# Four reorderings in an adaptive-norm FFN kernel: b_turn and mix_b, be_hi and be_lo, x_high, and a_low

## The chip, the cores and the metric

The kernel runs on one core of a Trainium2 chip. The metric is the device time of one execution in microseconds; the median of three runs of the kernel before is 516.81 us (516.46 to 517.14). The core has a matrix engine (TensorE, PE), a vector engine (VectorE, DVE), an activation engine (ScalarE, ACT), a general engine (GpSimd, POOL) and a queue for transfers (SyncE, SP). Each engine works through its own instruction stream in order, and they meet only at semaphores.

## The reference

```
conv = conv1d(x, weight, groups=4, taps=9, pad=4)          # x: 64 x 64 x 1024, fp32
y    = conv + (cond @ c_weight.T)[:, :, None] + bias[:, None]
base = y @ kernel + ffn_bias                               # 1024 x 1024
A_b, B_b = gate[b] @ lora_A, gate[b] @ lora_B              # 8 values of b, rank 32
delta = (y @ A_b.T) @ B_b.T + (y @ A_s.T) @ B_s.T          # b = group of 8 samples
out  = x + base + delta
```

The output is fp32. The shared low-rank term (A_s, B_s) is the same for all b, so the kernel adds it to the matrix once; the term of b is computed for each b.

## The kernel before

**Precision.** All operands of the large products are split in two: a high part that ScalarE rounds (`*_hi`, an ACTIVATE with Copy) and a low part, the difference, that GpSimd (in the prologue in part VectorE) computes (`*_lo`). A product then is three matmuls: hi x hi, lo x hi, hi x lo. So the usual chain for an operand is VectorE (raw value), ScalarE (high), GpSimd (low), TensorE.

**Work of TensorE.** The 64 samples are 8 groups b of 8; a group has four tiles g = 2h + t (h = 0, 1 and t = 0, 1), each 128 rows of y. A `unit(b, h)` makes the outputs of two tiles: for each tile, `dense` over k = 0 to 7 (six matmuls of 512 columns for each k, line 926) into `main[t]` and `lowrank(t)` (line 931). Inside the unit, `with_a(h)` (line 939) makes the first half of the low-rank term, y x A_b, for both tiles into the bank `rank`, and `fast(nb, nh, t)` (lines 881 to 883, nine matmuls) makes the convolution of the next unit's two tiles. `with_a` stands after k = 3 of tile 0. Its operand is `a_cur`: the high part is written by `a_high(b)` on ScalarE and the low part by `a_low(b)` on GpSimd. Ahead of `with_a` TensorE waits for `ylo_done` (all low parts of y of this unit), for `acur_done` (a_low of this b) and for `ax_summed`:

```python
pe.wait_ge(ylo_done, u * CT)
pe.wait_ge(acur_done, b + 1)
pe.wait_ge(ax_summed, u)
with_a(h)
```

**The other engines in a unit.** For `unit(b, h)` VectorE runs `ax_steps` (lines 761 and 763: the two halves of y x A are summed, and the low part of the sum is made), then for t = 0, 1 `y_pair` (the convolution result plus the condition term, and transposes into `y_stage`), `finish` (adds x, line 769) and `x_diff` (lines 641 and 643, the differences for the fast convolution of the unit after next), and in units with h = 0 the eight transposes of newly loaded x (`x_turns`, line 604). ScalarE runs `ax_high` (lines 506 and 509), in units with h = 1 `a_high(b + 1)`, and for each t two `y_high` and one `x_high` (lines 493 and 495). GpSimd follows ScalarE: in units with h = 1 first `a_low(b + 1)` (line 390), then for each t two `y_low` (line 380) and `x_low` (xd_lo at line 366, x_lo at line 368). Units (1, 0) to (6, 1) are a hardware loop over b = 1 to 6; unit (0, 1) before it and those of b = 7 after it are written out.

**Prologue.** Up to about 78 us the streams are ordered by hand. TensorE interleaves the 16 `merge(m)` (line 893: the product of the shared A and B, to be added to half a block of the kernel matrix), `mix_a` and `mix_b` (lines 905 and 918: the gate applied to lora_A and lora_B), four convolutions of each of the first two units (line 857) and `chunk(k)`, the dense work of unit (0, 0) for one k (12 matmuls). `merge(m)` writes one of two banks, so it waits for `w_add(m - 2)` (line 679), with which VectorE adds bank and matrix in place. `mix_b(s)` writes one of two `conv` banks, so mix_b(2) and (3) wait for `b_turn(0)` and `(1)` (line 688), VectorE's transposes into `be_raw`; mix_b(0) also waits for the load of `lb` (line 237, lora_B, 2 MB in one transfer). `w_high(k)` (ScalarE, line 499) and `w_low(k)` (GpSimd, line 385) split block k of the matrix when its two w_add are done, and `chunk(k)` waits for w_low(k). When all four b_turn are done, ScalarE splits `be_hi` (line 537) and GpSimd `be_lo` (line 411), and SP writes them to `b_cur` and to `b_scratch` in device memory, from where the later b are read. SP's load of the second group of x (line 244) waits for mix_b(3) and for two memsets that stand behind b_turn(3) on VectorE.

**The way into the loop.** In unit (0, 1) the order on ScalarE is `ax_high(1)`, `x_high(2, 0, 0)`, `x_high(2, 0, 1)`; on VectorE it is `x_diff(2, 1, 0, 0)`, `ax_steps(1)`, `x_diff(2, 1, 0, 1)`. TensorE's `lowrank(0)` of this unit waits for `axlo_done`, the last step of ax_steps(1). Here, unlike in the loop, both `fast` calls stand among the dense work of tile 1 (`late=True`).

Of the kernel before, what the change touches and what calls it, by code (L numbers as in the profile page):

```python
# [50 lines left out]
def adaln_ffn(nc, x, cond, cond_bias, conv_w, cond_w, gate, kern, bias,  # L51
# [12 lines left out]
    with ctx:  # L64
# [265 lines left out]
        def _(pool):  # L330
# [32 lines left out]
            def x_low(u, h, t):  # L363

                pool.wait_ge(xhi_done, u * 4 + (2 * t - 5))
                nc.gpsimd.tensor_tensor(xd_lo[:, t], xd[:, :, :], xd_hi[:, t].bitcast(F32), ALU.subtract).then_inc(xlo_done, 1)  # L366
                pool.wait_ge(xhi_done, u * 4 + (2 * t - 4))
                nc.gpsimd.tensor_tensor(x_lo[:, t, :, 0:NP], x_raw(2 * h + t, 0, NP), x_hi[:, t, :, 0:NP].bitcast(F32),  # L368
                                        ALU.subtract).then_inc(xlo_done, 1)
# [13 lines left out]
            def w_low(k):  # L383
                pool.wait_ge(whi_done, k + 1)
                nc.gpsimd.tensor_tensor(w_lo[:, k, :], w_raw[:, k, :], w_hi[:, k, :].bitcast(F32),
                                        ALU.subtract).then_inc(wlo_done, 1)

            def a_low(b):
                pool.wait_ge(ahi_done, b + 1)
                nc.gpsimd.tensor_tensor(a_part(1), a_row(b), a_part(0).bitcast(F32), ALU.subtract).then_inc(acur_done, 1)  # L390
# [14 lines left out]
            x_low_second(1)  # L405
            a_low(0)
            w_low(5)
            w_low(6)
            for b4 in range(RQ):
                pool.wait_ge(be_hid, b4 + 1)  # L410
                nc.gpsimd.tensor_tensor(be_lo[:, b4, :], be_raw[:, b4, :], be_hi[:, b4, :].bitcast(F32),
                                        ALU.subtract).then_inc(be_lod, 1)
            w_low(7)
            for i in range(CT):
                y_low_second(i)

            def unit(b, h, y=True, low=True):
                u = b * 2 + h
                if low and h == 1:
                    a_low(b + 1)  # L420
                if y:
                    for t in range(2):
                        y_low(u + 1, 1 - h, 2 * t)
                        y_low(u + 1, 1 - h, 2 * t + 1)
                        if low:
                            x_low(u + 2, h, t)

            x_low(2, 0, 0)
            x_low(2, 0, 1)
# [8 lines left out]
        def _(act):  # L438
# [35 lines left out]
            def y_high_first(u, i, order):  # L474
                t, mh = order[i]
                act.wait_ge(y_turned, u * CT + i + 1)
                nc.scalar.activation(y_part(y_hi, u, t, mh), y_stage[:, i % 2, :], ACT.Copy).then_inc(yhi_done, 1)
# [6 lines left out]
            def x_high(u, h, t):  # L484

                if isinstance(u, int) and u == 2:
                    act.wait_ge(conv_ready, 2 * CT)
                    act.wait_ge(b_first, 96)
                    act.wait_ge(be_out, 128)
                else:  # L490
                    act.wait_ge(conv_ready, u * FT + (3 * t - 7))
                act.wait_ge(xd_done, u * 4 + (2 * t - 7))
                nc.scalar.activation(xd_hi[:, t], xd[:, :, :], ACT.Copy).then_inc(xhi_done, 1)  # L493
                act.wait_ge(xd_done, u * 4 + (2 * t - 6))
                nc.scalar.activation(x_hi[:, t, :, 0:NP], x_raw(2 * h + t, 0, NP), ACT.Copy).then_inc(xhi_done, 1)  # L495

            def w_high(k):
                act.wait_ge(w_sum, 2 * k + 2)
                nc.scalar.activation(w_hi[:, k, :], w_raw[:, k, :], ACT.Copy).then_inc(whi_done, 1)
# [4 lines left out]
            def ax_high(u):  # L504
                act.wait_ge(ax_ready, u + 1)
                nc.scalar.activation(ax_sum[:, :], rank[R:2 * R, 0:2 * P], ACT.Copy).then_inc(ax_half, 1)  # L506
                act.wait_ge(ax_summed, u + 1)
                for q in range(2):
                    nc.scalar.activation(ax_st[q * R:(q + 1) * R, :], ax_sum[:, :], ACT.Copy).then_inc(axhi_done, 1)
# [21 lines left out]
            w_high(4)  # L531
            x_high_second(1)
            w_high(5)
            w_high(6)
            act.wait_ge(b_turned, RQ)
            for b4 in range(RQ):
                nc.scalar.activation(be_hi[:, b4, :], be_raw[:, b4, :], ACT.Copy).then_inc(be_hid, 1)
            w_high(7)

            act.wait_ge(w_mm, 2 * KC)  # L540
# [16 lines left out]
                            x_high(u + 2, h, t)  # L557

            y_high_first(1, 3, ORDER)
            ax_high(1)  # L560
            x_high(2, 0, 0)
            x_high(2, 0, 1)
            unit(0, 1, rank_first=False)
            with act.Fori(1, NB - 1) as b:
# [7 lines left out]
        def _(dve):  # L572
# [102 lines left out]
            def w_add(m):  # L675
                k, half = m // 2, slice((m % 2) * 512, (m % 2 + 1) * 512)
                dve.wait_ge(kern_in[k // 2], 64)
                dve.wait_ge(w_mm, m + 1)
                nc.vector.tensor_tensor(w_raw[:, k, half], w_bank(m), w_raw[:, k, half], ALU.add).then_inc(w_sum, 1)
# [6 lines left out]
            def b_turn(s):  # L686
                dve.wait_ge(b_mm, s + 1)
                nc.vector.transpose(
                    be_raw[:, :, :].rearrange("p b (o i) -> p i b o", o=R8)[:, s * 16:(s + 1) * 16],
                    conv[s % 2][:, :].rearrange("p (i r) -> p i r", r=R)).then_inc(b_turned, 1)  # L690
# [3 lines left out]
            for c in range(XH):  # L694
# [45 lines left out]
            nc.vector.tensor_tensor(t01_lo[:, :, :, :], t01_raw[:, :, :, :], t01_hi[:, :, :, :].bitcast(F32),  # L740
                                    ALU.subtract).then_inc(t01_split, 1)
            dve.wait_ge(t01_split, 2)
            w_add(10)
            w_add(11)
            b_turn(0)
            b_turn(1)
            w_add(12)
            w_add(13)
            b_turn(2)
            b_turn(3)  # L750
            nc.vector.memset(x_in[:, :, 0:HALO], 0.0).then_inc(halo_zero, 1)
            nc.vector.memset(x_in[:, :, HALO + L:], 0.0).then_inc(halo_zero, 1)
            for m in range(14, 16):
                w_add(m)
            nc.vector.memset(ax_st[STACK:ROWS, :].bitcast(F32), 1.0).then_inc(ones_put, 1)
            y_tile(0, 1, 0)
# [57 lines left out]
        def _(pe):  # L814
# [70 lines left out]
            def merge(m):  # L885
                if m < 2:
                    pe.wait_ge(as_lo, 4)
                    pe.wait_ge(bs_lo, 1)
                    pe.wait_ge(gmix_done, 1)
                    pe.wait_ge(ctx_done, 1)  # L890
                else:
                    pe.wait_ge(w_sum, m - 1)
                mm(w_bank(m), as_st[0:STACK, m // 2, :], bs_st[0:STACK, (m % 2) * 512:(m % 2 + 1) * 512],
                   start=True, stop=True).then_inc(w_mm, 1)
# [66 lines left out]
            def chunk(k, tiles=(0, 1)):  # L961
                if 0 in tiles:
                    pe.wait_ge(y0_lo, 2 if k < 4 else 4)
                    pe.wait_ge(wlo_done, k + 1)
                for t in tiles:
                    dense(0, t, k)
# [10 lines left out]
            merge(8)  # L977
            merge(9)
            chunk(2)
            merge(10)  # L980
            merge(11)
            chunk(3)
            mix_b(0)
            mix_b(1)
            merge(12)
            merge(13)
            chunk(4)
            mix_b(2)
            mix_b(3)
            merge(14)  # L990
            merge(15)
            pe.wait_ge(b_turned, RQ)
# [82 lines left out]
```

## Time and profile before

| what | before |
|---|---|
| median of three runs | 516.81 us |
| the profiled execution: time, span | 516.81 us, 515.0 us |
| TensorE matmul busy | 494.4 us (96%) |
| VectorE busy | 340.8 us (66%) |
| GpSimd busy | 268.3 us (52%) |
| ScalarE busy | 166.0 us (32%) |
| mean granted TensorE clock | 0.987 |

The span is the time from the first to the last instruction; the time of the execution is 1.8 us more. Busy time of an engine is the sum of its instructions' times, and a share is of the span. The granted clock says how fast TensorE was allowed to run (1.00 is 2.4 GHz, 0.50 is 1.2 GHz). In the timelines, matmuls overlap a little, so the start of one is a better mark than the end of the one before it.

### The profile page before, as it was taken

The numbers are of one execution on the slowest core, as the hardware profiler recorded it, in microseconds if no ns is written. First come the engines' busy times: TensorE is split into PE (matmuls) and PEld (weight loads), VectorE is DVE, ScalarE is ACT, GpSimd is POOL, SyncE is SP. The second block draws the span as 40 slices with busy tenths as digits, with TensorE's granted clock in tenths as the row PEclk, the third lists the DMA queues.
The fourth block names the chain that finished last, engine by engine and source line by source line (L and its number), as shares of the span: only waits on it lengthen the run. The fifth ranks groups of instructions, "written<-read, shape, count | busy, mean of one in ns | idle before, by whom it ended". The sixth has DMA issues, their size and how long they took to land.

```text
span 515.0 us, 6831 instructions
## 1 busy us (share of the span) xinstructions
PE 494.4 (96%) x2400; PEld 407.0 (79%) x2400; DVE 340.8 (66%) x389; ACT 166.0 (32%) x207; POOL 268.3 (52%) x154
## 2 busy tenths in 40 slices
PE   4799899989999999999999999999999999999995
PEld 3676588868888888888888888888888888888884
DVE  3888767887937495667938495768948495754411
ACT  2545422351423233331433234331523234331000
POOL 1567862874747438481656347471757247571100
PEclk9999899998999999999999999999999999999998
DMA  8996196853763419332663418431753413232212
GB/s 210 308 226 225 35 258 157 180 197 95 169 159 82 110 37 203 109 106 66 157 168 82 112 45 194 115 102 62 176 150 81 112 48 88 65 102 69 78 40 72
DMA packets 19575, 65.05 MB, mean 126 GB/s; under 512 B 3274, under 2 KB 3914, under 8 KB 18922
## 3 DMA queue, kind: packets, MB, share of 16 engines
q1 hardware_dynamic: 17690, 63.46, 47.2%
q10 hardware_dynamic: 1872, 1.41, 1.1%
q8 instruction: 8, 0.13, 0.1%
q14 instruction: 5, 0.04, 0.0%
HBM read 45.59 MB, written 18.87 MB: 125 GB/s over the span
## 4 chain that ended last, share of the span: by engine, by line
PE 87%; DVE 3%; issue 2%; POOL 1%; ACT 1%; DVEq 0%
PE main L926 64%; PE rank L939 6%; PE main L931 3%; PE conv L881 2%; PE conv L882 2%; PE conv L883 2%; PE main L905 1%; PE conv L857 1%; PE spare L883 1%; PE spare L882 1%; PE spare L881 1%; POOL y_lo L380 1%; POOL x_lo L368 1%; DVE t_lo L740 1%; DVE xd L641 0%
## 5 line engine op out<-in xcount | busy, mean ns | idle before, releaser
L926 PE MATMUL main<-w_hi,y_hi 128*128 128x512 f32 x512 | 160.4, 392 | 0.0
L926 PE MATMUL main<-w_hi,y_lo 128*128 128x512 f32 x512 | 159.9, 391 | 0.0
L926 PE MATMUL main<-w_lo,y_hi 128*128 128x512 f32 x512 | 159.7, 391 | 0.0
L380 POOL TENSOR_TENSOR y_lo<-y_stage,y_hi 128x512 fp32r<-128x512 f32 x56 | 88.1, 1594 | 85.1 <-ACT y_hi L482 85.1
L926 PEld LDWEIGHTS main<-w_lo,y_hi 128*128 128x128 f32 x512 | 96.4, 188 | 20.9
L926 PEld LDWEIGHTS main<-w_hi,y_lo 128*128 128x128 f32 x512 | 96.5, 188 | 20.5
L926 PEld LDWEIGHTS main<-w_hi,y_hi 128*128 128x128 f32 x512 | 96.1, 189 | 20.4 <-issue 0.2
L368 POOL TENSOR_TENSOR x_lo<-x_tr,x_hi 128x1024 fp32r<-128x1024 f32 x28 | 82.3, 2938 | 21.3 <-ACT x_hi L495 21.3
L366 POOL TENSOR_TENSOR xd_lo<-xd,xd_hi 128x512 fp32r<-128x512 f32 x28 | 45.1, 1610 | 56.9 <-ACT xd_hi L493 56.9
L495 ACT ACTIVATE x_hi<-x_tr 128x1024 fp32r<-128x1024 f32 x28 | 57.4, 2048 | 29.0 <-DVE x_tr L643 29.0
L482 ACT ACTIVATE y_hi<-y_stage 128x512 fp32r<-128x512 f32 x56 | 35.5, 633 | 95.5 <-DVE y_stage L661 95.5
L661 DVE STREAM_TRANSPOSE y_stage<-y_add 128x512 f32<-128x512 f32 x56 | 62.0, 1146 | 0.0
L761 DVE TENSOR_TENSOR ax_sum<-rank,ax_sum 32x256 f32<-32x256 f32 x16 | 6.6, 411 | 82.5 <-ACT ax_sum L506 82.5
L769 DVE TENSOR_TENSOR res<-main,res 128x1024 f32<-128x1024 f32 x31 | 37.6, 1214 | 18.9 <-PE main L931 18.8
L643 DVE TENSOR_TENSOR x_tr<-x_tr 128x512 f32<-128x512 f32 x28 | 46.5, 1661 | 1.0
L641 DVE TENSOR_TENSOR xd<-x_tr 128x512 f32<-128x512 f32 x28 | 41.5, 1482 | 1.7 <-POOL xd_lo L366 1.7
L493 ACT ACTIVATE xd_hi<-xd 128x512 fp32r<-128x512 f32 x28 | 17.8, 634 | 74.2 <-DVE xd L641 61.7
L604 DVE STREAM_TRANSPOSE x_tr<-x_in 128x512 f32<-128x512 f32 (+1 forms) x64 | 39.2, 675 | 2.2 <-DMA x_in<-in_x 2.2
L939 PE MATMUL rank<-y_hi,a_cur 128*64 128x256 f32 x128 | 30.4, 279 | 2.1 <-POOL y_lo L380 2.1
L506 ACT ACTIVATE ax_sum<-rank 32x256 f32<-32x256 f32 x16 | 6.0, 377 | 77.0 <-PE rank L939 77.0
L939 PE MATMUL rank<-y_lo,a_cur 128*64 128x256 f32 x128 | 30.4, 280 | 0.0
L652 DVE TENSOR_TENSOR y_add<-conv,ctx_all 128x512 f32<-128x512 f32 x28 | 19.3, 689 | 15.4 <-PE conv L883 15.0
(104 smaller groups left out, 496.4 us busy)
## 6 DMA issues: line engine op xcount, KB each, us to landing
res<-in_x SPq DMA_DIRECT2D x32, 512.0 KB
out<-res SPq DMA_DIRECT2D x31, 512.0 KB
x_in<-in_x SPq DMA_DIRECT2D x28, 512.0 KB, 11.8
w_raw<-in_L_ffn_kernel SPq DMA_DIRECT2D x16, 256.0 KB, 18.3
b_cur<-b_scratch SPq DMA_DIRECT2D x21, 128.0 KB, 2.5
la<-in_L_ffn_lora_A SPq DMA_DIRECT2D x4, 512.0 KB, 13.5
lb<-in_L_ffn_lora_B SPq DMA_DIRECT2D x1, 2048.0 KB, 15.2
b_scratch<-be_hi SPq DMA_DIRECT2D x4, 256.0 KB, 8.6
```

Of the source, the lines that this page charges most:

```text
L366: nc.gpsimd.tensor_tensor(xd_lo[:, t], xd[:, :, :], xd_hi[:, t].bitcast(F32), ALU.subtract).then_inc(xlo_done, 1)
L368: nc.gpsimd.tensor_tensor(x_lo[:, t, :, 0:NP], x_raw(2 * h + t, 0, NP), x_hi[:, t, :, 0:NP].bitcast(F32), ALU.subtract).then_inc(xlo_done, 1)
L380: nc.gpsimd.tensor_tensor(y_parity(y_lo, h, t, e), y_staged(e), y_parity(y_hi, h, t, e).bitcast(F32), ALU.subtract).then_inc(ylo_done, 1)
L482: nc.scalar.activation(y_parity(y_hi, h, t, e), y_staged(e), ACT.Copy).then_inc(yhi_done, 1)
L495: nc.scalar.activation(x_hi[:, t, :, 0:NP], x_raw(2 * h + t, 0, NP), ACT.Copy).then_inc(xhi_done, 1)
L604: nc.vector.transpose(x_tr[:, m0:m1, :, :].rearrange("p m n g -> p m (n g)"), blocks).then_inc(xt_done, 1)
L641: nc.vector.tensor_tensor(xd[:, :, :], x_block(0, 1, g), x_block(1, 0, g), ALU.subtract).then_inc(xd_done, 1)
L643: nc.vector.tensor_tensor(x_block(0, 0, g), x_block(0, 0, g), x_block(1, 0, g), ALU.subtract).then_inc(xd_done, 1)
L661: nc.vector.transpose(y_stage[:, e, :].rearrange("p (a l n c) -> p a n l c", a=2, l=2, n=SB), y_add[:, e, :].rearrange("p (a m n) -> p a n ...
L769: nc.vector.tensor_tensor(res[:, g, :], main[g % 2][:, :], res[:, g, :], ALU.add).then_inc(main_free, 1)
L926: mm(main[t][:, n * 512:(n + 1) * 512], lhs, rhs[:, k, n * 512:(n + 1) * 512], start=k == 0 and first, stop=False)
L939: last = mm(rank[0:2 * R, 0:2 * P], lhs, y[h][:, :, k, :], start=k == 0 and y is y_hi, stop=k == KC - 1 and y is y_lo)
```

## The change

Nothing is added or removed; instructions change places in their streams.

- TensorE: mix_b(0) and (1) go from behind chunk(3) to ahead of merge(10), and mix_b(2) and (3) from behind chunk(4) to ahead of merge(12).
- VectorE: b_turn(0) and (1) go ahead of w_add(10) and (11), b_turn(2) and (3) ahead of w_add(12) and (13); the two memsets of x_in go with them.
- ScalarE and GpSimd in the prologue: the four be_hi go ahead of w_high(6), the four be_lo ahead of w_low(6).
- ScalarE before unit (0, 1): x_high(2, 0, 0) goes ahead of ax_high(1).
- GpSimd in every unit with h = 1 (b = 0 to 6): a_low(b + 1) goes from the first place of the unit to the last.

```diff
--- before.py
+++ after.py
@@ -405,25 +405,25 @@
             x_low_second(1)
             a_low(0)
             w_low(5)
-            w_low(6)
             for b4 in range(RQ):
                 pool.wait_ge(be_hid, b4 + 1)
                 nc.gpsimd.tensor_tensor(be_lo[:, b4, :], be_raw[:, b4, :], be_hi[:, b4, :].bitcast(F32),
                                         ALU.subtract).then_inc(be_lod, 1)
+            w_low(6)
             w_low(7)
             for i in range(CT):
                 y_low_second(i)
 
             def unit(b, h, y=True, low=True):
                 u = b * 2 + h
-                if low and h == 1:
-                    a_low(b + 1)
                 if y:
                     for t in range(2):
                         y_low(u + 1, 1 - h, 2 * t)
                         y_low(u + 1, 1 - h, 2 * t + 1)
                         if low:
                             x_low(u + 2, h, t)
+                if low and h == 1:
+                    a_low(b + 1)
 
             x_low(2, 0, 0)
             x_low(2, 0, 1)
@@ -531,10 +531,10 @@
             w_high(4)
             x_high_second(1)
             w_high(5)
-            w_high(6)
             act.wait_ge(b_turned, RQ)
             for b4 in range(RQ):
                 nc.scalar.activation(be_hi[:, b4, :], be_raw[:, b4, :], ACT.Copy).then_inc(be_hid, 1)
+            w_high(6)
             w_high(7)
 
             act.wait_ge(w_mm, 2 * KC)
@@ -557,8 +557,8 @@
                             x_high(u + 2, h, t)
 
             y_high_first(1, 3, ORDER)
+            x_high(2, 0, 0)
             ax_high(1)
-            x_high(2, 0, 0)
             x_high(2, 0, 1)
             unit(0, 1, rank_first=False)
             with act.Fori(1, NB - 1) as b:
@@ -740,17 +740,15 @@
             nc.vector.tensor_tensor(t01_lo[:, :, :, :], t01_raw[:, :, :, :], t01_hi[:, :, :, :].bitcast(F32),
                                     ALU.subtract).then_inc(t01_split, 1)
             dve.wait_ge(t01_split, 2)
+            b_turn(0)
+            b_turn(1)
             w_add(10)
             w_add(11)
-            b_turn(0)
-            b_turn(1)
-            w_add(12)
-            w_add(13)
             b_turn(2)
             b_turn(3)
             nc.vector.memset(x_in[:, :, 0:HALO], 0.0).then_inc(halo_zero, 1)
             nc.vector.memset(x_in[:, :, HALO + L:], 0.0).then_inc(halo_zero, 1)
-            for m in range(14, 16):
+            for m in range(12, 16):
                 w_add(m)
             nc.vector.memset(ax_st[STACK:ROWS, :].bitcast(F32), 1.0).then_inc(ones_put, 1)
             y_tile(0, 1, 0)
@@ -977,16 +975,16 @@
             merge(8)
             merge(9)
             chunk(2)
+            mix_b(0)
+            mix_b(1)
             merge(10)
             merge(11)
             chunk(3)
-            mix_b(0)
-            mix_b(1)
+            mix_b(2)
+            mix_b(3)
             merge(12)
             merge(13)
             chunk(4)
-            mix_b(2)
-            mix_b(3)
             merge(14)
             merge(15)
             pe.wait_ge(b_turned, RQ)
```

## Rows read from the trace of the kernel before

**Rows 1.** TensorE's waits (line, releaser: us in total, times, longest)
```profile
PE rank L939 <- POOL y_lo L380: 2.1, 1, 2.1
```
**Rows 2.** Stretches: length, busy of PE, PEld, DVE, ACT, POOL, PEclk, DMA, GB/s
```profile
54.60:58.10 3.50, 3.50 (x9) 2.28 (x7) 1.82 (x3) 1.06 (x1) 3.50 (x4) 0.51 0.00 0
...
116.40:119.80 3.40, 3.40 (x12) 2.88 (x11) 1.08 (x3) 1.21 (x3) 2.25 (x1) 0.54 0.50 124
...
168.60:197.40 28.80, 28.80 (x136) 23.95 (x135) 20.87 (x27) 9.11 (x11) 12.85 (x7) 1.00 0.40 104
```
**Rows 3.** Timeline of TensorE, 45 to 62 us (start, us, instructions, idle before)
```profile
45.46 0.43 PE L893 MATMUL rank<-bs_st,as_st 96*128 96x512 f32 x1
...
48.77 1.94 PE L918 MATMUL conv<-lb,gmix 128*64 128x512 f32 x8
52.75 0.50 PE L893 MATMUL spare<-bs_st,as_st 96*128 96x512 f32 x1 [2.04 <-DVE w_raw L679]
...
61.24 0.74 PE L857 MATMUL conv<-x_hi,t_hi 128*128 128x256 f32 x4 [0.54 <-DVE be_raw L688]
```
**Rows 4.** The load of lb: issue in the SP timeline, and landing by tile
```profile
31.52 0.36 SPq L237 DMA_DIRECT2D lb<-in_L_ffn_lora_B  x1
...
DMA to landing us min/median/max: 15.2/15.2/15.2
```
**Rows 5.** Timelines of VectorE and GpSimd, 49 to 67 us
```profile
49.13 2.84 DVE L740 TENSOR_TENSOR t_lo<-t_raw,t_hi 128x512 fp32r<-128x512 f32 x1
52.01 0.69 DVE L679 TENSOR_TENSOR w_raw<-spare,w_raw 128x512 f32<-128x512 f32 x1
...
53.21 2.10 DVE L688 STREAM_TRANSPOSE be_raw<-conv 128x512 f32<-128x512 f32 x2
...
61.93 5.06 POOL L411 TENSOR_TENSOR be_lo<-be_raw,be_hi 128x512 fp32r<-128x512 f32 x4 [1.65 <-ACT be_hi L537]
```
**Rows 6.** Timelines of ScalarE, VectorE and TensorE, 85 to 92 us
```profile
85.76 0.38 ACT L506 ACTIVATE ax_sum<-rank 32x256 f32<-32x256 f32 x1 [8.49 <-PE rank L939]
...
88.51 2.02 ACT L495 ACTIVATE x_hi<-x_tr 128x1024 fp32r<-128x1024 f32 x1
...
85.64 1.10 DVE L643 TENSOR_TENSOR x_tr<-x_tr 128x512 f32<-128x512 f32 x1
...
87.97 0.42 DVE L763 TENSOR_TENSOR ax_st<-ax_sum,ax_st 32x256 fp32r<-32x256 f32 x1 [0.93 <-ACT ax_st L509]
...
91.03 0.63 PE L931 MATMUL main<-b_cur,ax_st 98*128 98x512 f32 x2
```
**Rows 7.** Timelines of VectorE and GpSimd, 45 to 49 us
```profile
45.78 3.43 DVE L667 TENSOR_TENSOR y_lo<-y_stage,y_hi 128x512 fp32r<-128x512 f32 x1 [0.44 <-ACT y_hi L477]
...
45.67 2.99 POOL L360 TENSOR_TENSOR x_lo<-x_tr,x_hi 128x1040 fp32r<-128x1040 f32 x1
```
**Rows 8.** Timelines of GpSimd and TensorE, 99 to 119 us
```profile
99.87 0.88 POOL L390 TENSOR_TENSOR a_cur<-a_eff,a_cur 128x256 fp32r<-128x256 f32 x1
...
107.48 2.95 POOL L368 TENSOR_TENSOR x_lo<-x_tr,x_hi 128x1024 fp32r<-128x1024 f32 x1 [1.04 <-ACT x_hi L495]
110.39 4.15 POOL L380 TENSOR_TENSOR y_lo<-y_stage,y_hi 128x512 fp32r<-128x512 f32 x2
...
115.75 2.90 POOL L368 TENSOR_TENSOR x_lo<-x_tr,x_hi 128x1024 fp32r<-128x1024 f32 x1
...
112.06 0.61 PE L926 MATMUL main<-w_hi,y_lo 128*128 128x512 f32 x2
114.79 0.30 PE L939 MATMUL rank<-y_hi,a_cur 128*64 128x256 f32 x1 [2.12 <-POOL y_lo L380]
```
**Rows 9.** Timelines of GpSimd and TensorE in the loop, b = 1 and b = 6
```profile
170.80 2.90 POOL L368 TENSOR_TENSOR x_lo<-x_tr,x_hi 128x1024 fp32r<-128x1024 f32 x1 [1.03 <-ACT x_hi L495]
...
458.60 2.90 POOL L368 TENSOR_TENSOR x_lo<-x_tr,x_hi 128x1024 fp32r<-128x1024 f32 x1 [1.04 <-ACT x_hi L495]
...
173.47 0.61 PE L926 MATMUL main<-w_hi,y_lo 128*128 128x512 f32 x2
173.93 0.28 PE L939 MATMUL rank<-y_hi,a_cur 128*64 128x256 f32 x1
```

## The prediction

> **What bounds the kernel now.** I read the page first, then who TensorE waited for, then its granted clock by stretches, then the timelines of the four engines around each wait. TensorE is the bound: once the loop over b runs it is busy in all 28.80 us of a unit at clock 1.00 [rows 2], so the other engines matter only where they hold it up. After 30 us it waits for another engine at two places that matter, 2.0 us before merge(12) [rows 3] and 2.1 us before with_a at 114.8 [rows 1]. After each, the clock stood at its lower level (1.2 instead of 2.4 GHz) for a stretch: 3.50 us at 0.51 and 3.40 us at 0.54 [rows 2], which cost 3.50 x 0.49 = 1.7 and 3.40 x 0.46 = 1.6 us. A wait of 0.54 us at 61.24 was followed by none: the next four matmuls of 256 columns took 0.74 us, the pace of full clock [rows 3]. Every delay of TensorE moves the whole rest of the stream, since nothing behind it has slack to give back.
>
> **Part 1: the order of mix_b, merge, b_turn and w_add, with be_hi/be_lo ahead of w_high(6)/w_low(6).** Nothing is added or removed; TensorE's work is the same. Before, the two merges at 45.2 end at 45.9, chunk(3) runs 2.85 us to 48.77, two mix_b take 1.94 us to 50.7, and merge(12) waits until 52.75 for w_add(10), which stood behind t_lo [rows 3, 5]. In the new order mix_b(0) comes at 45.2 and meets its operand: lb is issued at 31.5 and lands 15.2 us later, 46.7 to 47.1 with the 0.36 us of issue [rows 4]; I take 46.9. Then mix_b(0,1) to 48.8, two merges (0.6 us) to 49.4, chunk(3) to 52.3. mix_b(2) needs b_turn(0), which follows t_lo (49.13 + 2.84 = 51.97) and takes half of 2.10 us: 53.05, plus 0.25 us of wake-up as in [rows 8] (114.54 to 114.79) = 53.3. mix_b(3) ends at 55.2, w_add(10,11) at 54.1 + 2 x 0.65 = 55.4, merges to 55.9, chunk(4) to 58.75. On VectorE b_turn(2,3) end at 57.4 and w_add(12,13) at 58.7; merges 14 and 15 end at 59.25, where convolve(0,1,0) started at 61.24: -2.0 us. That holds at full clock. The new waits are 1.6 us (lb) and 1.0 us (b_turn); the first may bring a lower stretch of about 1.7 us, but most of it falls into chunk(3) ahead of the 1.0 us wait, which it replaces. I take -1.6; bounds -2.0 and, if lb lands some 2 us later, +0.5. Behind it, be_hi can run at 57.4 instead of 61.2 and SP's x_in, b_cur and b_scratch transfers start 3 to 4 us earlier, so they are hidden more than before. w_low(6) now stands behind four be_lo, which take 5.06 us and here begin near 58.8 instead of 61.93 [rows 5]; w_low(6) ends near 66.3 and chunk(6) asks for it near 68 (it stands 9 us behind convolve(0,1,0)). The cover is 2 us, and the price if it is gone is the shortfall itself.
>
> **Part 2: x_high(2,0,0) ahead of ax_high(1).** x_diff ends at 86.74, so x_hi would run from 86.8 for 2.02 us, and ax_sum, which ran at 85.76 [rows 6], can start at 88.8. From ax_sum to the end of ax_st on VectorE is 87.97 + 0.42 - 85.76 = 2.63 us, of which some 0.5 was VectorE still busy with x_diff until 86.74; without that 2.15, so ax_st ends at 90.95. ScalarE thus holds back VectorE (ax_steps, and x_diff of tile 1 queued behind it), and VectorE holds back lowrank(0) of TensorE, which went at 91.03 [rows 6]: with 0.25 of wake-up it goes at 91.2, a loss of 0.2 us. There is a second cost. GpSimd's x_lo starts as soon as x_hi ends (88.9 to 91.8), and the last step of the chain, ax_st <- ax_sum, ax_st, has both inputs in SBUF. A y_lo of VectorE of that kind, 0.69 us elsewhere, took 3.43 us from 45.78 while GpSimd's x_lo ran from 45.67 to 48.66 [rows 7]: it ended 0.55 us behind it. So ax_st ends at 92.1, lowrank(0) starts at 92.3: +1.3 us. Bounds +0.2 (not blocked) and +2.9 (blocked, and a lower clock stretch of 1.6 behind the gap). I take +1.3, by the row of the same kind. The Trainium skill, SBUF — State Buffer, section "SBUF: two separate sides", says that a VectorE operation with two SBUF inputs and a GpSimd operation lock each other out of a shared port pair for a whole instruction; by that rule it is the +1.3, without it the +0.2, and for 32 partitions no row of this trace shows it. What the swap brings, x_lo of tile 0 two us earlier, brings nothing: TensorE did not wait for x_lo.
>
> **Part 3: a_low(b + 1) behind the y_low and x_low of its unit (7 times).** with_a of the next b waits for y_lo and for a_low. It used to be early: in the first unit it ran at 99.87. Now it is queued behind x_low(.., 1). The first time: y_lo ended at 114.54 and let with_a go at 114.79; the last dense matmuls start at 112.06, so with_a's natural start is 112.5 [rows 8]. Behind y_lo comes xd_lo, x_lo ends at 115.75 + 2.90 = 118.65, a_low 0.88 us later at 119.5, with_a at 119.75: 4.95 us later than before. a_low's old place saves only 0.1 us, as y_lo waited for y_hi anyway. The lower clock afterwards cost 1.7 us before; behind a gap of 7.2 us I expect it to last longer, and add 0.8, halfway between nothing and one more such stretch.
>
> In the six units of the loop x_lo ends at 170.80 + 2.90 = 173.70, and the last of the six stands at 458.60, five periods of 57.56 us later [rows 9]. a_low then ends at 174.54 (GpSimd takes the next operation 0.04 us before the recorded end), with_a goes at 174.79 instead of 173.93: 0.86 us. Six times 0.86 = 5.2 us. No engine recovers it: the next fast, ax_steps and y_pair all follow with_a. Bounds: 6 x 0.6 = 3.6 if the spans of GpSimd are rough by a quarter microsecond; upwards only the clock.
>
> **Sum.** -1.6 + 1.3 + 4.95 + 0.8 + 5.2 = +10.65 us. The profiled execution took 516.81 us with a span of 515.0 (1.8 us around it), and is equal to the median 516.81, so the forecast is 527.5 us. Lower ends together: -2.0 + 0.2 + 4.85 + 0 + 3.6 = +6.7, 523.5; upper ends: 0.5 + 2.9 + 4.95 + 1.7 + 5.2 = +15.2, 532.0.
>
> **Rivals.**
> (B) The clock falls after each of the six short gaps too. A gap of 0.54 us did not do it and 2.04 us did; 0.86 is nearer the first. Each costs up to 1.6 us more: 527.5 + 9.6 = 537.
> (C) a_low fits in front of with_a inside the loop: with_a is not held there and only the first unit pays. For it: the margin is 0.86 us of a span that is 57.6 us long. Against it: from the first to the last of the six x_lo the place repeats. 527.5 - 5.2 = 522.3.
> (D) The other side: a_low is not the last thing with_a waits for. With x_lo and a_low out of its way, GpSimd gets to the second y_lo pair before TensorE reaches with_a at 112.5, and the 2.1 us wait with its 1.7 us of clock go as well: 516.8 - 1.6 - 2.3 - 1.7 = 511.2, faster. It decides at one point: a_low must end before 112.2. For it, x_hi and a_low do leave earlier. Against it, the y_lo of 110.39 begins as the x_lo of 107.48 ends, and that one waited for its x_hi [rows 8], which follows TensorE's own conv of the unit and is not moved; and a_low now comes after two further operations.
> (E) The edits cancel or reach no path of TensorE: 516.8. It would need with_a not to ask for a_low of its own b; it does.
>
> **Chances.** Forecast 0.74, B 0.07, C 0.10, D 0.05, E 0.02, other 0.02. The range 521.5 to 532 takes in C and the forecast's own bounds and leaves out B and D. A measurement of this kernel tells about 0.2% (1.0 us) from no change: faster 0.05, same 0.02, slower 0.93.
>
> **What would show it.** Part 1 right: convolve(0,1,0) starts near 59.5 with a wait of TensorE for lb near 45.3. Part 2: lowrank(0) of unit (0, 1) waits for ax_st about 1 us. Part 3: TensorE's longest wait is for a_cur of a_low, about 7 us before with_a of b = 1, and six waits of 0.7 to 0.9 us for the same releaser; busy time of TensorE grows only by clock. It is wrong if those waits name y_lo, or if the loop's period stays at 57.56 us and does not grow to 58.4.

## The result and the profile after

The changed kernel took 524.61 us in the median of four runs (523.46 to 527.23), the kernel before 516.94 us beside it (516.46 to 517.14): ratio 1.0156, 95% interval 1.0118 to 1.0196. A second comparison of the same two kernels, with more runs of the kernel before, gave 525.41 us (524.04 to 527.38) against 515.3 us (513.87 to 517.32), ratio 1.0203 (1.0177 to 1.0229). The change makes the kernel slower by 8 to 10 us. The forecast was 527.5 us in a range of 521.5 to 532.

The profiled execution took 525.66 us with a span of 523.9 us, 8.9 us longer than the span before. First, who TensorE waited for after 30 us (line, releaser: us in total, times, longest), to be held against [rows 1]:

```profile
PE rank L937 <- POOL a_cur L390: 9.1, 6, 6.7
PE conv L916 <- DMA lb<-in_L_ffn_lora_B: 1.2, 1, 1.2
PE conv L916 <- DVE be_raw L688: 1.1, 1, 1.1
PE main L929 <- DVE ax_st L761: 0.9, 1, 0.9
PE rank L937 <- issue: 0.5, 1, 0.5
```

The wait of with_a (line 937 here) no longer names y_lo: it names a_cur, the low part that a_low writes. One wait is 6.7 us and five are 0.5; the seventh stands in the row with "issue" as its releaser, 0.5 us ahead of the with_a of b = 7, which starts 0.1 us behind the end of its a_low (470.36). The waits for lb, be_raw and ax_st are the three new ones of the prologue and of unit (0, 1). In the timeline of TensorE they stand here:

```profile
46.81 1.94 PE L916 MATMUL conv<-lb,gmix 128*64 128x512 f32 x8 [1.22 <-DMA lb<-in_L_ffn_lora_B]
...
53.28 2.00 PE L916 MATMUL conv<-lb,gmix 128*64 128x512 f32 x8 [1.14 <-DVE be_raw L688]
...
58.98 0.64 PE L855 MATMUL conv<-x_hi,t_hi 128*128 128x256 f32 x4
...
89.59 0.73 PE L929 MATMUL main<-b_cur,ax_st 98*128 98x512 f32 x2 [0.91 <-DVE ax_st L761]
...
118.02 0.47 PE L937 MATMUL rank<-y_hi,a_cur 128*64 128x256 f32 x1 [6.67 <-POOL a_cur L390]
...
177.93 0.61 PE L924 MATMUL main<-w_hi,y_lo 128*128 128x512 f32 x2
179.03 0.33 PE L937 MATMUL rank<-y_hi,a_cur 128*64 128x256 f32 x1 [0.49 <-POOL a_cur L390]
...
470.46 0.30 PE L937 MATMUL rank<-y_hi,a_cur 128*64 128x256 f32 x1 [0.54 <-issue]
```

Read as shifts against the rows of before: convolve(0,1,0) 61.24 [rows 3] to 58.98 is -2.3 us. lowrank(0) of unit (0, 1) 91.03 [rows 6] to 89.59 is -1.4. with_a of b = 1 114.79 [rows 8] to 118.02 is +3.2. with_a of b = 2 173.93 [rows 9] to 179.03 is +5.1. The end of the span is +8.9. So 2.3 to 2.5 us are won ahead of 78 us, 1.1 are lost at lowrank, 4.6 at the first with_a, 1.2 to the clock behind it, and some 4.3 in the loop, 0.7 for each b. The 0.5 us that the profile prints for a wait of the loop begins at the modelled end of the matmul before it. By the starts, with_a of b = 2 comes 1.10 us behind that matmul instead of 0.46, and one round of the loop takes 58.3 us instead of 57.56.

The releasers, in the timelines of VectorE and GpSimd (start, us, instruction):

```profile
87.93 1.61 DVE L761 TENSOR_TENSOR ax_st<-ax_sum,ax_st 32x256 fp32r<-32x256 f32 x1 [0.93 <-ACT ax_st L509]
...
86.37 2.89 POOL L368 TENSOR_TENSOR x_lo<-x_tr,x_hi 128x1024 fp32r<-128x1024 f32 x1 [0.99 <-ACT x_hi L495]
...
114.31 2.84 POOL L368 TENSOR_TENSOR x_lo<-x_tr,x_hi 128x1024 fp32r<-128x1024 f32 x1
117.12 0.85 POOL L390 TENSOR_TENSOR a_cur<-a_eff,a_cur 128x256 fp32r<-128x256 f32 x1
...
175.26 2.90 POOL L368 TENSOR_TENSOR x_lo<-x_tr,x_hi 128x1024 fp32r<-128x1024 f32 x1 [1.02 <-ACT x_hi L495]
178.12 0.86 POOL L390 TENSOR_TENSOR a_cur<-a_eff,a_cur 128x256 fp32r<-128x256 f32 x1
```

ax_st took 1.61 us where it took 0.42 before [rows 6]; it ran against x_lo, which ends at 89.26. a_low runs directly behind the x_lo of tile 1, and with_a starts 0.05 us after a_low's end, at 117.97 and at 178.98.

The granted clock around the long wait (columns as in [rows 2]; PEclk is the third number from the end):

```profile
113.90:118.20 4.30, 0.18 (x1) 0.19 (x2) 0.00 (x0) 0.19 (x1) 4.06 (x3) 0.50 0.42 65
118.20:123.90 5.70, 5.70 (x22) 5.22 (x22) 0.83 (x2) 1.21 (x3) 0.00 (x0) 0.50 0.38 137
```

It fell to 0.50 while TensorE was still waiting, and stayed there for 5.70 us of work, which costs 2.85 us instead of the 1.6 us of before.

### The profile page after: what moved, and what is told of

The parts are those of the page before. It is cut to its first block, busy times and chain, and to the rows that moved or that the text cites. A ratio compares the mean times of both kernels' runs of the same rounds, so it can differ in the third digit from the quotient of the medians.

```text
span 523.9 us, 6832 instructions
## 1 busy us (share of the span) xinstructions
PE 495.0 (94%) x2400; PEld 407.7 (78%) x2400; DVE 339.6 (65%) x389; ACT 166.2 (32%) x207; POOL 267.1 (51%) x154
## 4 chain that ended last, share of the span: by engine, by line
issue 32%; PE 28%; POOL 27%; DVE 5%; ACT 2%; POOLq 0%; DVEq 0%
PE main L924 19%; POOL y_lo L380 12%; POOL x_lo L368 9%; POOL xd_lo L366 6%; PE rank L937 2%; PE main L903 1%; PE conv L855 1%; PE main L929 1%; POOL a_cur L390 1%; DVE x_tr L604 1%; ACT x_hi L495 1%; DVE xd L641 1%; PE conv L879 1%; PE conv L881 1%; PE conv L880 1%
## 5 line engine op out<-in xcount | busy, mean ns | idle before, releaser
L643 DVE TENSOR_TENSOR x_tr<-x_tr 128x512 f32<-128x512 f32 x28 | 44.0, 1571 | 1.0
L937 PE MATMUL rank<-y_hi,a_cur 128*64 128x256 f32 x128 | 31.9, 288 | 9.7 <-POOL a_cur L390 9.1
L937 PE MATMUL rank<-y_lo,a_cur 128*64 128x256 f32 x128 | 31.5, 286 | 0.0
```

What stands on the lines that cost most here:

```text
L643: nc.vector.tensor_tensor(x_block(0, 0, g), x_block(0, 0, g), x_block(1, 0, g), ALU.subtract).then_inc(xd_done, 1)
L937: last = mm(rank[0:2 * R, 0:2 * P], lhs, y[h][:, :, k, :], start=k == 0 and y is y_hi, stop=k == KC - 1 and y is y_lo)
```

## The experiments

Theory A: each wait of the trace is a term by itself, and the terms add up along TensorE's stream. Against it stood rivals on the single terms: that the prologue's gain is given back, that the loss is one wait at b = 1 and not the loop, that blocking on a shared resource is not what makes ax_st slow.

The whole times scatter by some 3 us from one execution to the next. So each trace is also read between marks, the starts of the same matmuls in every kernel: convolve(0,1,0) at about 60 us, lowrank(0) of unit (0, 1) at about 90, with_a of b = 1, of b = 2 and of b = 7. The table has the lengths between them in us, one execution each:

| kernel | convolve to lowrank(0) | lowrank(0) to with_a, b = 1 | with_a, b = 1 to b = 2 | with_a, b = 2 to b = 7 |
|---|---|---|---|---|
| before | 29.79 | 23.76 | 59.14 | 287.80 |
| changed | 30.61 | 28.43 | 61.01 | 291.43 |
| changed, again | 30.61 | 28.44 | 59.93 | 291.38 |
| part 1 | 29.55 | 23.65 | 57.59 | 287.79 |
| part 1, be_hi and be_lo as before | 29.55 | 23.68 | 57.58 | 287.80 |
| part 2 | 30.68 | 23.80 | 57.59 | 287.80 |
| part 3 | 29.57 | 28.36 | 61.00 | 291.45 |
| parts 1 and 2 | 30.61 | 23.78 | 59.16 | 287.80 |
| a_low last in the loop only | 29.62 | 23.66 | 59.78 | 291.37 |
| parts 1 and 2, a_low in the middle | 30.61 | 24.62 | 59.18 | 287.80 |
| parts 1 and 2, ax_st apart from x_lo | 29.55 | 24.42 | 57.59 | 287.80 |
| first faster version | 29.54 | 21.77 | 59.40 | 287.80 |
| second faster version | 29.54 | 22.05 | 58.03 | 287.80 |

The first column is about 1 us longer in the five rows that have part 2 and no edit against it. The second holds the first wait of with_a. The third is 57.6 us with no lower clock behind that wait, and 1.6 us more with a stretch of it; where a_low is last in the loop it also holds the first short wait of 0.7 us. The last is 3.6 us longer there, five times 0.7. No loss in one column is made good in the next.

### Part 1 alone

The edits to TensorE, VectorE, w_high(6), w_low(6), be_hi and be_lo as in the change; x_high and a_low as before.

> Part 1 alone (mix_b, b_turn, be_hi and be_lo), the rest as before. Theory A, the parts add up: in the changed kernel convolve(0,1,0) starts 2.3 us earlier and the first lowrank 2.5 us, and here nothing takes it back, so 516.9 - 2.5 = 514.4 us, with the 2.1 us wait for y_lo and its stretch of lower clock where they were. Rival B, the gain is given back: the chain that ends in y_lo does not start earlier (it hangs on the load of the second x or on b_scratch), TensorE waits longer at with_a of b = 1, and the time is 516.9.

Measured: 513.93 us (512.29 to 515.9, 12 runs) against 515.71 us (29 runs), ratio 0.9966 (0.9949 to 0.9983), so -1.8 us (-2.6 to -0.9). TensorE in this kernel, first in the timeline, then the stretch behind with_a:

```profile
88.48 0.63 PE L929 MATMUL main<-b_cur,ax_st 98*128 98x512 f32 x2
...
112.13 0.30 PE L937 MATMUL rank<-y_hi,a_cur 128*64 128x256 f32 x1 [2.00 <-POOL y_lo L380]
```
```profile
112.20:118.00 5.80, 5.80 (x34) 5.05 (x35) 2.25 (x5) 1.87 (x4) 3.77 (x2) 1.00 0.45 88
```

lowrank(0) and with_a start 2.55 and 2.66 us earlier than before [rows 6, 8], and the wait for y_lo is 2.0 us as it was. Theory A holds and B falls: nothing takes the gain back. These marks are held against one execution of before that had both stretches of lower clock; the medians give 1.8 us, and 2.5 is in the interval. The stretch brings something new: its clock is 1.00. The same wait of 2.0 us was followed by the lower clock in the execution of before, and here by none.

### Part 2 alone

```diff
+            x_high(2, 0, 0)
             ax_high(1)
-            x_high(2, 0, 0)
```

> Part 2 alone: x_high(2, 0, 0) ahead of ax_high(1). Theory A: ax_st is made late and blocked behind GpSimd's x_lo, lowrank(0) of unit (0, 1) starts 1.1 to 1.3 us later, and since the chain to y_lo follows TensorE the time is 518.0 us. Rival B: the delay of lowrank came from part 1 (TensorE early, the x chain not), so alone this swap costs at most 0.2 us: 517.0. Rival C: an earlier x_lo shortens the wait for y_lo: 515.5.

Measured: 515.34 us (513.67 to 517.67, 12 runs) against 515.71 us, ratio 0.9995 (0.9976 to 1.0014). VectorE and TensorE in the timeline, then the stretches behind the two waits of 2 us:

```profile
89.25 1.64 DVE L763 TENSOR_TENSOR ax_st<-ax_sum,ax_st 32x256 fp32r<-32x256 f32 x1 [0.93 <-ACT ax_st L509]
...
90.95 0.72 PE L931 MATMUL main<-b_cur,ax_st 98*128 98x512 f32 x2 [0.92 <-DVE ax_st L763]
```
```profile
54.00:58.00 4.00, 4.00 (x17) 2.65 (x19) 3.05 (x4) 1.92 (x2) 4.00 (x3) 1.00 0.00 0
...
114.80:120.00 5.20, 5.20 (x31) 4.58 (x32) 1.73 (x4) 1.89 (x4) 3.79 (x2) 1.00 0.39 66
```

The trace agrees with theory A: ax_st is slow and lowrank waits 0.92 us, with part 1 absent, so the wait comes from this swap and B's origin for it falls. The time does not show it: 518.0 us was expected, and the interval allows +0.7 us at most. The marks settle the cost itself: convolve to lowrank(0) takes 30.68 us here, as in the other kernels with this swap, and 29.5 to 29.8 in those without it, and lowrank(0) to with_a takes 23.80 us, as before, so the 1 us does not come back. In this execution something else hides it: both stretches of lower clock of before are missing. Over the executions the lower clock was also rarer: the mean granted clock was 0.996 or 0.997 in three of the 12, and at most 0.993 in all 74 executions of the kernel before that were taken with the experiments. Whether the swap has a part in that or it is chance stays open.

### Part 3 alone

```diff
-                if low and h == 1:
-                    a_low(b + 1)
                 if y:
...
+                if low and h == 1:
+                    a_low(b + 1)
```

> Part 3 alone: a_low(b + 1) last in its unit. Theory A: the wait ahead of with_a of b = 1 grows by 4.6 us and its stretch of lower clock costs 1.2 us more, and six waits in the loop cost 0.7 us each: 4.6 + 1.2 + 4.3 = +10.1, 527.0 us. Rival B: without part 1 the places differ and the six waits vanish or the lower clock is no longer than before: 522 to 526.

Measured: 523.88 us (523.68 to 524.71, 5 runs) against 515.71 us, ratio 1.0167 (1.0145 to 1.0189), +8.6 us (+7.5 to +9.7). Its waits:

```profile
PE rank L939 <- POOL a_cur L390: 9.2, 6, 6.7
...
PE spare L893 <- DVE w_raw L679: 2.0, 1, 2.0
...
PE rank L939 <- issue: 0.5, 1, 0.5
```

The pattern is that of the changed kernel, 6.7 us once and six times 0.5, in a kernel that has nothing else of the change. The waits explain 4.6 + 4.3 = 8.9 us, and the clock is at 0.50 behind the long wait. From lowrank(0) to the end of the span the trace takes 434.2 us against 424.0 of before, +10.2, which is theory A's +10.1. The median is below that, and the 10.1 us lies above the interval. In this trace the difference lies ahead of lowrank(0), which starts at 88.60 us instead of 91.03 although part 3 changes nothing there: the stretch of lower clock behind merge(12) is missing, and the first 45 us were 0.6 us shorter. That all five executions were as lucky is not shown.

### Parts 1 and 2, a_low back

> Parts 1 and 2, a_low in its old place. Theory A: -2.5 + 1.2 = -1.3, 515.6 us. Rival B: part 2 costs nothing by itself or part 1 is given back: 514.4 or 518.0 us.

Measured: 515.33 us (513.33 to 516.44, 12 runs) against 515.71 us, ratio 0.9984 (0.9968 to 1.0001). The median agrees with theory A (515.6) and is 1.4 us above that of part 1 alone, the size that part 2 was given, but the two intervals overlap. The wait of lowrank for ax_st is 0.9 us as in part 2 alone. Without a_low's move, the change would have been slightly faster or equal.

### a_low last in the loop only

```diff
-                if low and h == 1:
+                if low and h == 1 and isinstance(b, int):
                     a_low(b + 1)
...
+                if low and h == 1 and not isinstance(b, int):
+                    a_low(b + 1)
```

> a_low last in the six units (b, 1) of the loop only; in unit (0, 1) it keeps its first place. Theory A: six waits of 0.7 us and nothing at with_a of b = 1 beyond the old 2.1 us for y_lo: +4.2 us, 519.9 (before here 515.7). Rival B: most of the loss of part 3 is the one wait at b = 1 with its lower clock, and short gaps in the loop are partly taken back: +1 to +2. Rival C: short gaps bring the lower clock in some executions: more than +6 us.

Measured: 519.14 us (518.26 to 521.4, 6 runs) against 516.27 us, ratio 1.0064 (1.0042 to 1.0087), +3.3 us (+2.2 to +4.5). Its waits:

```profile
PE rank L941 <- POOL a_cur L390: 2.4, 5, 0.5
...
PE rank L941 <- POOL y_lo L380: 2.0, 1, 2.0
PE rank L941 <- issue: 0.5, 1, 0.5
```

The 4.2 us of theory A are in the interval; B's +1 to +2 and C's more than +6 are not. From lowrank(0) to the end of the span the trace takes 428.1 us, 4.1 more than before. Short waits in the loop are not taken back and brought no lower clock in this trace. The first with_a waits 2.0 us for y_lo again. So the loss of part 3 divides into the loop, here, and the long wait at b = 1, the rest.

### a_low in the middle of its unit

Parts 1 and 2, and a_low(b + 1) behind x_low of tile 0.

```diff
                         if low:
                             x_low(u + 2, h, t)
+                        if low and h == 1 and t == 0:
+                            a_low(b + 1)
```

> Parts 1 and 2, and a_low(b + 1) in the middle of its unit: behind x_low of tile 0, ahead of y_low of tile 1. Theory A, only the last place hurts: in the loop GpSimd had 0.66 us idle there, so y_lo of tile 1 is 0.2 us later and no wait appears; in unit (0, 1) y_lo of tile 1 starts 0.85 us later, so with_a of b = 1 does too: 515.3 + 0.85 = 516.2. Rival B, any later place hurts because with_a waits for a_low itself: 520 or more.

Measured: 516.1 us (514.87 to 518.23, 12 runs) against 516.27 us, ratio 1.0006 (0.9991 to 1.0022). GpSimd in unit (0, 1), and the only wait of with_a:

```profile
108.26 1.73 POOL L390 TENSOR_TENSOR a_cur<-a_eff,a_cur 128x256 fp32r<-128x256 f32 x1
109.95 3.31 POOL L380 TENSOR_TENSOR y_lo<-y_stage,y_hi 128x512 fp32r<-128x512 f32 x2
```
```profile
PE rank L937 <- POOL y_lo L380: 2.9, 1, 2.9
```

The wait grows from 2.0 to 2.9 us, as expected (+0.85), the loop has none, and the time is the 516.2 expected. The way there was a little different: a_low took 1.73 us here instead of 0.88, and the two y_lo 3.31 instead of 4.15, so the two together took the expected 5.0 us. It is the place behind x_low of tile 1 that costs in the loop, not a later place as such: until there GpSimd had slack in the loop, and behind it none.

### ax_st and x_lo kept apart

Parts 1 and 2; GpSimd's x_lo of x_low(2, 0, 0) waits for ax_st of unit (0, 1).

```diff
                 pool.wait_ge(xhi_done, u * 4 + (2 * t - 4))
+                if isinstance(u, int) and u == 2 and t == 0:
+                    pool.wait_ge(axlo_done, 2)
```

> Parts 1 and 2, and the x_lo of x_low(2, 0, 0) on GpSimd also waits until ax_st of unit (0, 1) is made, so the two never run together. Theory A, blocking: ax_st takes 0.42 us instead of 1.61 and the 0.9 us wait of lowrank(0) goes; x_lo of tile 0 then runs 88.4 to 91.3, holds x_diff of tile 1 up, and 0 to 0.5 us come back as a wait for x_lo of tile 1: 515.3 - 0.7 = 514.6. Rival B, ax_st is slow for another reason (its place behind x_diff, a late read of ax_sum): it stays at 1.6 us, 515.3 or more.

Measured: 514.32 us (513.31 to 516.66, 12 runs) against 516.27 us, ratio 0.9971 (0.9956 to 0.9987). VectorE, GpSimd and TensorE:

```profile
88.21 0.42 DVE L763 TENSOR_TENSOR ax_st<-ax_sum,ax_st 32x256 fp32r<-32x256 f32 x1 [0.93 <-ACT ax_st L511]
...
88.77 3.74 POOL L370 TENSOR_TENSOR x_lo<-x_tr,x_hi 128x1024 fp32r<-128x1024 f32 x1 [3.13 <-DVE ax_st L763]
...
88.81 0.62 PE L931 MATMUL main<-b_cur,ax_st 98*128 98x512 f32 x2
98.64 0.50 PE L881 MATMUL conv<-x_hi,t_hi 128*128 128x512 f32 x1 [0.31 <-POOL x_lo L370]
```

With the same order on ScalarE, ax_st is back at 0.42 us and lowrank's wait is gone; x_lo now meets x_diff of tile 1 and takes 3.74 us instead of 2.89. The blocking is shown, and B falls. More comes back than the wait of 0.31 us for an x_lo: in the table the first column is 1.06 us shorter than with parts 1 and 2 as they are, and the second 0.64 us longer, 0.4 us net. The median agrees with the 514.6 expected, but part of its distance from 515.33 is then clock.

### The order inside part 1

Part 1 without its edits to ScalarE and GpSimd; against part 1 whole:

```diff
+            w_high(6)
             act.wait_ge(b_turned, RQ)
...
-            w_high(6)
             w_high(7)
...
+            w_low(6)
             for b4 in range(RQ):
...
-            w_low(6)
             w_low(7)
```

> Of part 1 only the order of mix_b, merge, b_turn and w_add; be_hi and be_lo stay behind w_high(6) and w_low(6). Theory A: the gain is all in TensorE's order of waits, 514 us as part 1 whole. Rival B: be_hi and be_lo ahead are what brings b_cur early; without it lowrank(0) waits for b_cur and a part of the gain goes: 515 to 516.

Measured: 513.05 us (512.33 to 517.31, 12 runs) against 515.3 us, ratio 0.997 (0.9949 to 0.9992). The gain is that of part 1 whole, and lowrank(0) waits for nothing in the trace: be_hi and be_lo ahead bring nothing that can be measured, and B falls. Its trace has one row to note:

```profile
PE conv L916 <- DMA lb<-in_L_ffn_lora_B: 3.2, 1, 3.2
```

The wait for lb is 3.2 us here and 1.2 us above: part 1 ties TensorE to a transfer whose landing varies. The lower clock came behind this wait, and convolve(0,1,0) starts at 61.54 us, so in this execution nothing is left of the gain of 2.3 us at that mark.

### The changed kernel again

The changed kernel, unaltered.

> The changed kernel once more, beside more runs of the kernel before. The terms read so far give -2.5 + 1.2 + 4.6 + 4.3 = +7.6 us from waits alone, and up to 2.9 us of half clock behind the 6.7 us wait against up to 1.7 us behind the old one. Theory A: 523.5 to 525 with before at 516, a ratio of 1.016. Rival: the first +7.7 us was drawn from few runs of a kernel whose clock varies, and it is +9 to +10.

Measured: the second comparison at the top, +10.1 us. It is the rival that fits this time: the first +7.7 us stood against four runs of the kernel before that all lay at 516.5 to 517.1, while 74 later ones spread over 513.9 to 517.3. The wait for lb was 3.1 us in this trace, with the lower clock behind it, and convolve(0,1,0) starts at 61.04 us instead of 58.98.

### Two versions that are faster than both

Both take part 1 and leave a_low and x_high where they were. The first puts GpSimd's y_low of tile 1 ahead of the x_lo of tile 0 in unit (0, 1):

```diff
+                if isinstance(b, int) and b == 0:
+                    y_low(2, 0, 0)
+                    y_low(2, 0, 1)
+                    xd_low(3, 1, 0)
+                    y_low(2, 0, 2)
+                    y_low(2, 0, 3)
+                    xx_low(3, 1, 0)
+                    x_low(3, 1, 1)
...
```

> Part 1 alone, and in unit (0, 1) GpSimd takes y_low of tile 1 ahead of x_lo of tile 0 (xd_lo of tile 0 stays ahead of both); a_low in its old place. Theory A: the remaining 2.0 us wait at with_a of b = 1 is the x_lo that stands in front of y_lo: y_lo of tile 1 ends about 1.1 us after its y_hi instead of 4 us, the wait goes or shrinks under 0.5 us; x_lo of tile 0 is then late by up to 1 us for fast(1, 1, 0). 513.9 - 1.0 to -2.5: 511.5 to 513. Rival B: y_lo is held by VectorE's x_diff all the same, the wait stays at 2 us and x_lo comes later too: 514 to 516.

> Part 1 with y_low of tile 1 ahead of x_lo of tile 0 in unit (0, 1), once more beside the next: 512.5 us, with a wait of 1.6 us for that x_lo.

Measured: 512.5 us, ratio 0.994 (0.9918 to 0.9962), and again 512.65 us, 0.996 (0.9942 to 0.9978). The wait for y_lo is gone, and 1.6 us of it came back behind it: more than the 1 us expected. By the marks all of it came back: from lowrank(0) to the end of the span the trace takes 422.26 us, and that of part 1 alone 422.32. What is left is that no lower clock followed this wait in either trace; beside it in the same comparison, part 1 without its be_hi and be_lo edits had 513.05 us, so a gain over part 1 is not shown.

```profile
PE conv L892 <- POOL x_lo L373: 1.6, 1, 1.6
```

The second leaves GpSimd's order and moves VectorE's x_diff, which had run against y_lo:

```diff
+                if isinstance(b, int) and b == 0:
+                    finish(b, 2 * h + 1)
+                    dve.wait_ge(ylo_done, (u + 1) * CT)
+                    x_diff(u + 2, b + 1, h, 1)
+                    return
```

> Part 1; GpSimd's order as before, but in unit (0, 1) VectorE runs finish(0, 3) first and x_diff of tile 1 only when y_lo of tile 1 is made. Theory A: y_lo took 4.15 us for two because x_diff of tile 1 (both inputs in SBUF) ran against it; alone it takes 2.6, so the 2.0 us wait of with_a shrinks to about 0.4, and x_lo of tile 0 is in time: 513.9 - 1.6, and the lower clock behind it in fewer executions, 511.5 to 512.3. Rival B: y_lo does not depend on x_diff: wait 2 us, and x_diff later for nothing, 514.

Measured: 511.99 us (511.4 to 512.93, 6 runs) against 515.3 us, ratio 0.9944 (0.9926 to 0.9962). GpSimd and TensorE:

```profile
107.95 2.58 POOL L380 TENSOR_TENSOR y_lo<-y_stage,y_hi 128x512 fp32r<-128x512 f32 x2
...
110.78 0.30 PE L942 MATMUL rank<-y_hi,a_cur 128*64 128x256 f32 x1 [0.40 <-POOL y_lo L380]
```

The two y_lo take 2.58 us instead of 4.15 [rows 8], and the wait is 0.40 us instead of 2.1. Some 0.4 us come back behind it, most of them at the next with_a, of unit (1, 1), which TensorE now reaches before its y_lo is made:

```profile
135.68 4.24 POOL L380 TENSOR_TENSOR y_lo<-y_stage,y_hi 128x512 fp32r<-128x512 f32 x2
...
139.97 0.33 PE L942 MATMUL rank<-y_hi,a_cur 128*64 128x256 f32 x1
```

From lowrank(0) to the end of the span it takes 421.17 us, 1.15 less than part 1 alone. The old wait was made of the same blocking as ax_st's: two VectorE operations with both inputs in SBUF, the x_diff of tile 1, ran beside GpSimd's y_lo. In the kernel before:

```profile
109.58 1.77 DVE L641 TENSOR_TENSOR xd<-x_tr 128x512 f32<-128x512 f32 x1
111.39 2.00 DVE L643 TENSOR_TENSOR x_tr<-x_tr 128x512 f32<-128x512 f32 x1
```

## Why the prediction was right, and which sizes were off

**The mechanism.** with_a waits for a_low, and a_low behind the x_low of tile 1 is the last thing made: right, at all seven places. Rival D fell, because GpSimd is not done with y_lo at TensorE's natural arrival (111.2 in the changed kernel, y_lo 108.97 + 4.15 = 113.1). C fell by the loop-only kernel, B by the clock, which stays at 1.00 in the loop. The signs named for part 3 came as said but for a size: the loop's period grew to 58.3 us (58.4 forecast), and the profile prints the short waits as 0.5 us, not 0.7 to 0.9, the sixth without naming a_low.

**The first wait, +4.95 forecast.** 6.67 - 2.12 = +4.55. Half of the 0.4 us too much is the wake-up: I took 0.25 us from the end of GpSimd's operation to with_a, as it is where with_a of b = 1 waits for y_lo (107.95 + 2.58 = 110.53 and 110.78 in the last kernel above too), and behind a_low it was 0.05. Behind the y_lo of unit (1, 1) above it was 0.05 too (139.92 and 139.97), so it is not a matter of y_lo or a_low alone; why they differ is not shown. The rest: from the end of y_lo to that of a_low it took 4.85 us, 0.1 less than worked out, and y_lo ended 0.1 us closer to TensorE's arrival than before.

**The six waits, 0.86 each, 5.2 forecast.** 4.3 in all, 0.71 each. The mis-sized step is the same 0.05 instead of 0.25: 178.12 + 0.86 = 178.98, with_a at 179.03. That makes 0.66 of the 0.86.

**The clock behind the first wait, +0.8 forecast.** +1.25 in this execution (5.70 x 0.50 less 1.6; the prediction wrote 1.7 for the old one here, and its own rows give 1.6). The direction and rough size were right, but neither price is a constant. The old 2 us wait at with_a had no lower clock behind it in the traces of part 1 alone and of part 2 alone, and had it in those of parts 1 and 2 and of a_low last in the loop only. Behind the 6.7 us wait it was there in all three traces, at a price of 2.7, 1.6 and 2.7 us by the table (third column, less 57.6 and the 0.7 of the loop's first wait). The prediction read one execution as the rule.

**Part 1, -1.6 forecast.** The marks came out as worked: lb at 46.81, mix_b(2) at 53.28, convolve(0,1,0) at 58.98 (59.25 forecast). -2.3 at this point, -2.5 at lowrank, because neither new wait brought the lower clock in this execution, for which I had taken 0.4 off; the kernel with it alone was 1.8 us faster. The bound on a late lb was needed: mix_b(0) started 1.7 and 2.2 us later in two other traces, and convolve(0,1,0) at 61.04 and 61.54 us, -0.2 and +0.3 where +0.5 was the bound. There the wait for b_turn is gone, as the prediction had it.

**Part 2, +1.3 forecast.** ax_st took 1.61 us and ended 0.28 us after x_lo's 89.26; lowrank waited 0.91 us and lost 1.1. Here the Trainium skill was weighed, SBUF — State Buffer, section "SBUF: two separate sides", which says that such a pair of operations exclude each other for a whole instruction. The traces agree, for 32 partitions too: 1.61 and 1.64 us beside x_lo, 0.42 apart from it. In time, the swap alone could not be told from nothing, so this term rests on the marks: 30.6 to 30.7 us from convolve to lowrank(0) in five traces with it, and 29.5 to 29.8 in the eight without it and in the one with ax_st kept apart.

**The sum.** +10.65 forecast, +8.9 in the profiled execution, +7.7 and +10.1 in the two comparisons. The terms as measured are -2.5 + 1.1 + 4.55 + 1.25 + 4.3 = +8.7; all but the clock came out lower than forecast, so the errors hardly cancel and the sum is 2 us too high. The forecast of 527.5 also stands on a kernel before of 516.8 us, and its later medians were 515.3 to 516.3. That the second comparison comes so close to +10.65 is in part luck of the two sets of executions.

## What to carry to other kernels

An operation with slack can be moved later only as far as its slack goes: write down when its consumer arrives and when the engine comes free at the new place, for the loop and for the units around it apart, since here the loop lost 0.7 us and the first unit 4.6 by the same move. Before an engine's wait is treated by reordering its releaser, look at what the releaser runs against: the y_lo that held TensorE was long because of VectorE operations beside it, and moving them took 1.15 us off the trace of part 1, while a better place in GpSimd's queue took nothing off it. Where whole times scatter more than an effect, measure it between two marks of the same trace. A price read behind one wait in one execution, of the clock above all, is a draw and not a constant.

## What the runs showed of the hardware

- A wait of TensorE of 2.0 to 2.2 us is followed by a stretch at half clock in some executions and in others not, at the same place of the same work: at with_a in three of seven traces, at merge(12) in two of four. A wait of 2.1 us for lb had it too, and so had all the longer ones: 2.9 us for y_lo, 3.1 and 3.2 for lb, and the 6.7 us wait in all three traces taken, where the clock fell during the wait. No wait of 1.6 us or less behind 40 us had it. The kernel before spreads over 3.4 us (513.9 to 517.3) over its executions.
- Part of that scatter arises ahead of every edit: between 21 and 30 us the granted clock was 0.50 for 3.4 us in ten traces and for 6.8 us in four, and in the four traces with the old order of TensorE merge(11) starts at 44.83 to 46.07 us.
- From the end of the releasing operation to with_a of b = 1 it took 0.25 us where y_lo was the releaser and 0.05 us where a_low was; from y_lo to with_a of unit (1, 1), in the last kernel, and from ax_st to lowrank it took 0.05 us.
- An operation of VectorE on 32 partitions and 256 elements, 0.42 us alone, took 1.61 to 1.64 us beside a GpSimd operation. Two y_lo of GpSimd on 128 partitions took 2.58 us alone and 4.15 us beside two VectorE operations, which in turn took 1.77 and 2.00 us instead of 1.06 and 1.13.
